# Scatters tied to scan steps two apart, logits made inside their own chunk, in a fused attention and expert kernel

## The diff under test

Each of the eight scatters of chunk c waits for a step of the scan of its own: number k for step 16 (c + 1) + 10 + 2k. Those of chunk 6 whose step lies behind the scan (k from 3 on) go behind tiles 0 to 4. The scatters of chunk 7 go behind tiles 8, 9, 11, 12, 14, 15, 17 and 18; 24 tiles stand unrolled instead of 16. The logits of the first three blocks of a chunk are made in steps 5, 9 and 13 of the chunk itself and those of the fourth in step 1 of the next; positions move from step 10 to step 7 and the router's exp from step 9 to step 5.

```diff
--- before.py
+++ after.py
@@ -876,13 +876,15 @@
         s_w2r = sem("second_weights_ready")
         s_tpass = sem("gpsimd_tile_wait_passed")
 
+        UNROLLED = SPREAD + RX
+
         def over_tiles(eng, step, late=None):
-            for i in range(SPREAD // RX):
+            for i in range(UNROLLED // RX):
+                if late and i == SPREAD // RX:
+                    late()
                 for k in range(RX):
                     step(i, k, i * RX + k, True, True)
-            if late:
-                late()
-            with eng.Fori(SPREAD // RX, NS // RX) as i:
+            with eng.Fori(UNROLLED // RX, NS // RX) as i:
                 for k in range(RX):
                     step(i, k, i * RX + k, True, True)
             for k in range(RX - 1):
@@ -910,6 +912,15 @@
 
             end = eng.value_load(ends[0:1, e:e + 1], min_val=0, max_val=E * CAP - P)
             eng.dma_start(xg_dram[bass.ds(end, P), :], pad[:, e, :]).then_inc(s_fill, 16)
+
+        def scatter_step(c, k):
+
+            return (c + 1) * TC + 10 + 2 * k
+
+        behind_scan = [(NCH - 2, k) for k in range(2 * JT) if scatter_step(NCH - 2, k) >= T]
+        scatter_tiles = dict(enumerate(behind_scan))
+        scatter_tiles.update((RX + k + k // 2, (NCH - 1, k)) for k in range(2 * JT))
+        assert len(behind_scan) < RX and scatter_step(NCH - 3, 2 * JT - 1) < T
 
         with nc.Block() as block:
             @block.sync
@@ -987,7 +998,6 @@
                     if not scan_on:
                         pe.wait_ge(s_h2, T + 1)
                     if m == 1:
-                        pe.wait_ge(s_rin, 16)
                         pe.wait_ge(s_init, 1)
                     for j in range(TC):
                         if scan_on:
@@ -1006,39 +1016,46 @@
                                 mm = column_products(pe, 6 - m % 2, k * P, (k + 1) * P, outputs, wo[:])
                                 if k == JT - 1:
                                     mm.then_inc(s_y, 1)
+                        if scan_on and j in (5, 9, 13):
+                            if j == 5 and m == 0:
+                                pe.wait_ge(s_rin, 16)
+                            if j == 5 and 1 <= m < NCH - 1:
+                                pe.wait_ge(s_ea, m)
+                            if j == 5 and m == NCH - 1:
+                                pe.wait_ge(s_tab, ALINKS)
+                            logits(m, (j - 5) // JT)
                         if not route_on:
                             continue
                         c = m - 1
-                        at_lg, at_rt = (2, 3) if scan_on else (7, 6)
-
-                        def logits(k):
-                            mm = column_products(pe, at_lg, k * E, (k + 1) * E, tile(k), rwT[:])
-                            if k == JT - 1:
-                                mm.then_inc(s_lg, 1)
+                        at_rt = 3 if scan_on else 6
 
                         def rows_of(k):
-                            mm = column_products(pe, at_rt, k * P, (k + 1) * P, tile(k), ident[:])
+                            mm = column_products(pe, at_rt, k * P, (k + 1) * P, states(o, k), ident[:])
                             if k == JT - 1:
                                 mm.then_inc(s_rt, 1)
 
-                        def tile(k):
-                            return h2[o][:].rearrange("p t b -> p (t b)")[:, k * P:(k + 1) * P]
-
+                        if j == 1:
+                            logits(c, JT - 1)
                         if j == 2:
                             pe.wait_ge(s_slot, c + 1)
                         if 2 <= j < 2 + JT:
                             if scan_on:
-                                logits(j - 2)
                                 rows_of(j - 2)
                             elif j == 2:
                                 for k in range(JT):
-                                    logits(k)
-                                for k in range(JT):
                                     rows_of(k)
-                        if j == 10 and scan_on:
+                        if j == 7 and scan_on:
                             positions(c, 4, 0)
                         if j == 13 and scan_on and c == CA + 1:
                             table_rows(0)
+
+                def states(r, k):
+                    return h2[r][:].rearrange("p t b -> p (t b)")[:, k * P:(k + 1) * P]
+
+                def logits(c, k):
+                    mm = column_products(pe, 2 if c < NCH - 1 else 7, k * E, (k + 1) * E, states(c % 2, k), rwT[:])
+                    if k == JT - 1:
+                        mm.then_inc(s_lg, 1)
 
                 def positions(c, bank, lo):
                     pe.wait_ge(s_sel, c + 1)
@@ -1107,7 +1124,7 @@
                             act.wait_ge(s_r, t + 1)
                             act.activation(h2[r][:, j, :], ps[r][:, j * B:(j + 1) * B], ACT.Tanh,
                                            bias=bias2[:]).then_inc(s_h2, 1)
-                        if route_on and scan_on and j == 9:
+                        if route_on and scan_on and j == 5:
                             act.wait_ge(s_ea, m)
                             act.activation(ex[:], lg[:], ACT.Exp).then_inc(s_eb, 1)
 
@@ -1166,11 +1183,17 @@
                         return
                     if not scan_on:
                         return
-                    c, o = m - 1, 1 - m % 2
+                    c = m - 1
                     pool.wait_ge(s_slot, c + 2)
                     for k in range(2 * JT):
-                        pool.indirect_dma_start(xg_dram, bass.IndirectOffsetOnAxis(slotu[o][:, k:k + 1], 0),
-                                                rows[o][:, k, :], None).then_inc(s_sc[o], 16)
+                        if scatter_step(c, k) < T:
+                            pool.wait_ge(s_h2, scatter_step(c, k) + 1)
+                            scatter(c, k)
+
+                def scatter(c, k):
+                    o = c % 2
+                    pool.indirect_dma_start(xg_dram, bass.IndirectOffsetOnAxis(slotu[o][:, k:k + 1], 0),
+                                            rows[o][:, k, :], None).then_inc(s_sc[o], 16)
 
                 chunks(step)
 
@@ -1179,11 +1202,11 @@
                     pool.sem_inc(s_tpass, 1)
                     pool.indirect_dma_start(yg_dram, bass.IndirectOffsetOnAxis(xr[k][:, D:].bitcast(U32), 0),
                                             yr[k][:], None).then_inc(s_ys[k], 16)
-                    if isinstance(s, int) and RX <= s < RX + 2 * JT:
-                        if s == RX:
+                    if isinstance(s, int) and s in scatter_tiles:
+                        c, n = scatter_tiles[s]
+                        if (c, n) == (NCH - 1, 0):
                             pool.wait_ge(s_slot, NCH + 1)
-                        pool.indirect_dma_start(xg_dram, bass.IndirectOffsetOnAxis(slotu[1][:, k:k + 1], 0),
-                                                rows[1][:, k, :], None).then_inc(s_sc[1], 16)
+                        scatter(c, n)
 
                 over_tiles(pool, step)
 
```

## What the kernel has to compute

```python
x = x + attn(cond(cond_1024, x, ...))   # gated scan over T=128, then attention with relative positions, 16 heads
x = x + ffn(cond2(x, cond_1024, ...))

def cond2(x, h0, Wx, Wh, b):            # the second scan
    xp = jnp.einsum('ntd,dh->nth', x, Wx) + b
    def step(prev_h, xp_t):
        next_h = jnp.tanh(xp_t + prev_h @ Wh)
        return (next_h, next_h)
    _, h = jax.lax.scan(step, h0, jnp.swapaxes(xp, 0, 1))
    return jnp.swapaxes(h, 0, 1)

def ffn(x, router_w, w1, b1, w2, b2):   # 8 experts, top 2
    logits = jnp.einsum('bnc,ec->bne', x, router_w)
    probs = jax.nn.softmax(logits, axis=-1)
    weights, idx = jax.lax.top_k(probs, 2)
    weights = weights / (weights.sum(axis=-1, keepdims=True) + 1e-09)
    ...                                  # gelu(x @ w1 + b1) @ w2 + b2 of the two chosen experts, weighted
```

## The kernel as it stood

| what | before |
|---|---|
| median of 3 runs | 749.21 us |
| profiled execution, its own time | 753.76 us |
| span of the profiled execution | 751.4 us |
| mean granted TensorE clock | 0.909 |
| busy: PE / DVE / ACT / POOL | 589.5 / 433.5 / 393.1 / 400.2 us |
| first and last start of the second scan's tanh (L1108) | 426.4 and 572.6 us |
| first and last start of the scatters of the scan (L1172) | 448.1 and 580.1 us |
| mean duration: tanh L1108 / scatter L1172 / scatter L1180 | 288 / 973 / 1115 ns |

### One profiled run, no edit

How to read it: one execution, slowest core, us unless ns; L and a number is a source line. 1 busy time by engine, 2 the same in 40 slices (tenths; PEclk the granted TensorE clock), 3 DMA queues, 4 the chain that set the end, 5 groups by cost and what they waited for, 6 DMA issues and landing times. The chain is left out here.

```text
span 751.4 us, 27301 instructions
## 1 busy us (share of the span) xinstructions
PE 589.5 (78%) x10479; PEld 445.0 (59%) x10479; DVE 433.5 (58%) x2041; ACT 393.1 (52%) x1112; POOL 400.2 (53%) x433
## 2 busy tenths in 40 slices
PE   2888888888889999999988675444445977999993
PEld 1565565555667677677757332222222977999993
DVE  1666666666578677787763244334444653456775
ACT  4666666666226555555545232222222755899893
POOL 3455445445168789877784213344444365566552
PEclk9999999999999999999999876666675888999997
DMA  7265555555787577766660232230021123225453
GB/s 244 114 233 219 198 217 198 206 202 207 257 232 203 162 202 202 196 171 175 196 226 3 101 127 90 93 93 30 30 51 38 33 72 78 59 70 154 148 154 101
DMA packets 111940, 108.66 MB, mean 145 GB/s; under 512 B 7136, under 2 KB 85472, under 8 KB 111440
## 3 DMA queue, kind: packets, MB, share of 16 engines
q1 hardware_dynamic: 107120, 97.66, 41.1%
q0 software_dynamic: 4320, 8.89, 3.4%
q10 hardware_dynamic: 384, 0.52, 0.2%
HBM read 59.43 MB, written 45.52 MB: 140 GB/s over the span
## 5 line engine op out<-in xcount | busy, mean ns | idle before, releaser
L515 POOL TENSOR_TENSOR sc<-sc,mx 128x1024 f32<-128x1024 f32 x64 | 121.2, 1899 | 51.0 <-DVE mx L673 51.0
L406 POOL TENSOR_SCALAR QD<-q_all,mask 128x128 f32<-128x128 f32 x126 | 88.8, 717 | 98.6 <-DVE pre L361 95.6
L673 DVE CUSTOM_DVE_ANT_0 sc<-banks,s2t 128x128 f32<-128x128 f32 x512 | 112.1, 286 | 47.5 <-PE banks L566 45.2
L1180 POOL DMA_INDIRECT expert_outputs<-yr,xr x71 | 79.2, 1115 | 71.1 <-issue 37.0
L1172 POOL DMA_INDIRECT expert_inputs<-rows,slotu x56 | 54.5, 973 | 93.4 <-DVE slotu L1333 78.5
L731 ACT ACTIVATE PT<-banks 128x512 f32<-128x512 f32 x128 | 69.8, 596 | 63.1 <-PE banks L579 63.1
L1108 ACT ACTIVATE h<-banks,bias 128x32 f32<-128x32 f32 x128 | 36.8, 288 | 111.2 <-PE banks L420 56.7
L420 PE MATMUL banks<-h,wh 128*32 128x32 f32 x1016 | 38.3, 227 | 70.9 <-ACT h L1108 39.4
L1126 ACT ACTIVATE hid<-banks,w1b 128x128 f32<-128x128 f32 x284 | 81.1, 368 | 21.9 <-PE banks L1069 10.9
L420 PEld LDWEIGHTS banks<-h,wh 128*32 128x32 f32 x1016 | 22.7, 123 | 108.6 <-ACT h L1108 74.0
L352 DVE COPY s2stage<-banks 128x512 f32<-128x512 f32 (+1 forms) x90 | 76.6, 852 | 16.5 <-PE banks L253 16.5
(11 more groups left out here) (145 smaller groups left out, 1054.7 us busy)
## 6 DMA issues: line engine op xcount, KB each, us to landing
s_scratch<-s2stage SPq DMA_DIRECT2D x32, 1024.0 KB, 4.8
s2t<-s_scratch SPq DMA_DIRECT2D x64, 512.0 KB, 4.9
xr<-expert_inputs SPq DMA_DIRECT2D x71, 64.5 KB
xz<-in_xz SPq DMA_DIRECT2D x8, 512.0 KB, 5.9
yb<-expert_outputs SPq DMA_DIRECT2D x16, 256.0 KB
w2all<-in_w2b SPq DMA_DIRECT2D x8, 320.0 KB
w1a<-in_w1b SPq DMA_DIRECT2D x8, 258.0 KB
k_all<-in_xT SPq DMA_DIRECT2D x1, 2048.0 KB, 10.0
```

Source lines behind the costliest of these rows:

```text
L406: op = pool.tensor_scalar(QD[G % 3][:, :, h, :], q_all[:, :, quad(G)].rearrange("p b t -> p t b"), mask[:, h:h + 1], None, ALU.mult)
L515: pool.tensor_tensor(sc[U % RING][:], sc[U % RING][:], mx[U % RING][:].unsqueeze(2).broadcast_to([P, HH, T]), ALU.subtract)\
L673: op = dve.tensor_tensor_reduce(out=sc[r][:, h, :], in0=ps[2 * (U % 2) + h // 4][:, h % 4 * T:(h % 4 + 1) * T], in1=s2t[r][:, h, :], scale ...
L1180: pool.indirect_dma_start(yg_dram, bass.IndirectOffsetOnAxis(xr[k][:, D:].bitcast(U32), 0), yr[k][:], None).then_inc(s_ys[k], 16)
```

## A guess before measuring

The second scan, with TensorE and ScalarE passing each step back and forth, was taken to bound the kernel; 749 - 41 (scan) - 5 (scan's end) - 1 (chunk 7's scatters) = 702 us, range 680 to 742 us.

## Measured

The kernel now needs 3.2% less time.

The changed kernel takes 724.19 us (median of 4 runs, 722.31 to 729.07) against 749.22 us before: 25.0 us less. The ratio, estimated over all runs, is 0.9676 with a 95% interval of 0.9642 to 0.9710. The profiled execution took 724.73 us, its span is 721.8 us. The profiled execution of before (753.76 us) was 4.5 us above its median, so the two traces differ by 29.6 us where the medians differ by 25.0.

The account below looks back on a forecast made before the run.

Parts of the forecast that it names:

- the burst is what costs: Second scan: a burst of eight scatters costs about 9.2 us; six bursts inside the scan cost 55 us.
- 0.3 us are left per scatter: Second scan, scatters at most every second step: 2.4 us per chunk instead of 9.2, gaining 41 us over six chunks.
- single scatters seem harmless: Expert stage: one scatter of 1.15 us runs and the gelu behind it starts without an idle gap.
- the routing work stays off the path: Routing in the scan: it only moves by some steps and stays off the path; no gain was assigned to it.
- about 6 us from the end of the scan and the first tiles: About 5 us from five chunk 6 scatters moved behind tiles, perhaps 1 us from chunk 7's thinner scatters.
- The slower side: Scan: each scatter holds one step 1.24 us, 9.9 us per chunk; about 754 us; chance of slower by over 0.2%: 0.13.

## Looking back

### Why the direction was right and the gain half of what was forecast

**The main cause.** The change gained 25.0 us (749.22 to 724.19 us) because scatters two scan steps apart, and the last ones moved behind tiles, no longer add up their holds on TensorE's signals to ScalarE. Before, eight scatters went out 1.27 us apart in every chunk; the tanhs behind them waited 1.6, 4.8 and 4.0 us instead of 0.4 us, about 9.2 us more per chunk. With the scatters' waits for scan steps taken out and the earlier routing kept, the kernel took 748.75 us, as before; with these waits and the routing as it was before, 730.14 us; with the scatters one step apart instead of two, 739.74 us. The long waits for something remote fell from 54.5 to 5.8 us.

**Forecast: the burst is what costs, six of them inside the scan, 55 us; thinning it out brings time.** Right. It was read from the waits of the tanh, and taking the scatters' waits for scan steps out brought the whole time back (748.75 us).

**Forecast: a scatter starts at most every second step, and 0.3 us are left per scatter, 2.4 us per chunk, so a gain of 41 us in the scan.** This is the step that failed, in its size. The scan got shorter by 24.8 us, 16 us less than forecast. A well-spaced scatter leaves one tanh waiting 0.9 us instead of 0.45 us, and the first two scatters of a chunk, still only 1.26 us apart, are followed by waits of 1.9 and 1.6 us: 5.1 us of stall in a chunk of 16.9 us. Over the whole scan 28.2 us of stall were left, where the forecast left 14 us. Besides, TensorE ran more of the scan at its lower clock: the granted clock fell from 0.66 to 0.53 (from 448 us to the end of the scan), and at the lower clock an undisturbed step takes 0.74 us instead of 0.68 us. By these steps that is about 3 us in the scan: some eight steps in each of six chunks, 0.06 us each. That the spread stalls are what kept the clock down fits this, but was not run by itself.

**Forecast: single scatters seem harmless, as in the expert stage.** Wrong, and from a row that could not show it. The gelu there got its signal 1.39 us behind the start of the scatter, which is when a hold is over; and until 593.97 us ScalarE was busy copying weights, so a short hold would not have shown at all. When each scatter was made to start behind TensorE's product instead of behind the tanh, 0.4 us later in the step and still two steps apart, the kernel took 709.99 us: a product that ended 0.37 us behind the scatter's start was not delayed at all, one that ended 1.04 us behind it was delayed by 0.44 us, and one at 0.54 us by 0.76 us. The price of a scatter hangs on where the next signal falls in it, so one undisturbed sample is no price.

**Forecast: the routing work stays off the path.** Right as far as its own time goes: without the waits for scan steps the earlier logits, positions and exps changed nothing (748.75 us). But they are worth about 6 us with these waits (730.14 to 724.19 us, 92.3 to 86.4 us of idle time before the tanhs), since otherwise the slots come so late that four scatters find their steps passed and go out close together. I had not seen that the spacing depends on them.

**Forecast: about 6 us from the end of the scan and the first tiles.** The sum is near, in part by luck: the stretch between the last tanh and the first gelu gained 9.3 us (14.1 to 4.8 us) where 5 us were forecast, and the tiles, from which 1 us was to come, lost 2.6 us, as they took over five scatters: 6.7 us together.

**The slower side: every scatter holds up one step by 1.24 us, 754 us.** It did not come: the 1.24 us at the head of a burst already had a second scatter in it. The measured price of a well-spaced scatter was 0.45 us.

**What the signal is held by.** 51 plain stores of 128 rows of the same size, issued by SyncE during the scan, left the waits as they were (725.82 us). All but the first were issued shortly before a scatter or during one, whose hold could hide theirs; behind the first, a product that ended 0.98 us after its issue was not held. So the amount of rows on their way is not what sets the waits. GpSimd's part in making a scatter fits all runs, but its queue and the scattered addresses were not ruled out. The Trainium skill, GPSIMD Engine Reference, section 4, says that such a DMA is made by a pair of GpSimd's cores that generate the descriptors and ring the doorbells; the runs fit that, but none of them looked inside a scatter. The Trainium skill, Perfetto Trace Analysis, section on the Tensor Engine instruction, says that the end of a matmul in the profile is computed, and that the signal goes out only when PSUM has acknowledged the writes. The trace agrees that the two can lie apart: a record of a product that ends at 505.07 us, and its tanh at 505.63 us. Whether the product is late or only its signal can therefore not be told from these runs, and stays open. The Trainium skill, Advanced Engine Details and Errata, section Network/Comms, gives 50 to 100 ns for reading a semaphore from a sequencer; undisturbed, a tanh starts 0.06 us behind the recorded end of its product, which agrees with that figure; the 4.38 us in a burst (512.42 to 516.80 us) are far more than such a read, so something else holds the signal there.

### What to carry to other kernels

Where two engines hand each small step to each other, look at what GpSimd's indirect DMAs do to the waits between them, even when neither engine has anything to do with the DMA. Space such DMAs by steps of the chain itself, see to it that their inputs are there early enough that none finds its step passed, and try which point of a step they start from: here the spacing was worth 18 us, inputs that are early enough 6 us more, and starting behind the product instead of the tanh another 14 us. Before a price is taken from one row, ask at what point of the disturbance that row's signal fell.

### What the runs showed of the hardware that was not expected

- An indirect scatter of 128 rows, 0.96 us on GpSimd, delays a TensorE signal that falls 0.54 us (by 0.76 us), 0.85 us (by 0.50 us) or 1.04 us (by 0.44 us) behind its start; it was let go 1.36, 1.41 and 1.54 us behind the start. At 0.12 us in the middle of a chunk and at 0.37 us there was no delay, but at 0.35 us behind the first scatter of a chunk there was one of 0.18 us, and at 0.11 us behind the third scatter, behind a close pair, one of 1.1 us.
- Scatters that follow at 1.26 us hold such signals on beyond that: waits of 1.9 us for two, up to 6.30 us in a burst of eight (the tanh at 559.35 us of the kernel before). The signal the other way, from ScalarE to TensorE, came on time in the bursts looked at: a product started 0.05 us behind the end of its tanh in the burst too (517.09 and 517.14 us).
- TensorE's signal to VectorE is late in a burst of the kernel before too. The product of the attention output ends at 510.66 us, and the VectorE instruction that waits for it starts at 513.95 us, 3.3 us later, after 0.74 us of idle time:

```profile
510.25 0.41 PE L420 MATMUL banks<-wo,q_all 128*32 128x128 f32 x8
...
513.95 0.69 DVE L1207 TENSOR_TENSOR x1r<-banks,x1r 128x512 f32<-128x512 f32 x1 [0.74 <-remote]
```

- Stores of as many rows by SyncE, 51 times in the scan beside the scatters, cost nothing that can be measured (725.82 us against 724.19 us).
- The first scatter of each chunk starts about 0.5 us later behind its step than the other seven, also where its slots had been ready for two steps; the cause is open.
